# A graph network kernel on one core: the first seven gathers of the middle stage move to the end of the stage before it

## The chip, the cores and the metric

The kernel runs on one core of a Trainium2 chip. The metric is the device time of one execution in microseconds, as the median of several executions. A core has five engines with an instruction stream each: TensorE (PE, with its weight loads shown as PEld), VectorE (DVE), ScalarE (ACT), GpSimd (POOL) and SyncE (SP). They meet through semaphores: an instruction waits until a semaphore has reached a value, and raises another when it is done. A letter q behind an engine's name in the rows (POOLq) stands for instructions of its sequencer: waits, branches, loads of registers and the drain at the end of a stage.

## The reference, cut to what matters

A graph of 3125 nodes with 32 features and 50000 edges goes through an attention layer and then through a spline network: two spline convolutions that yield a shift for each node, and a last convolution with the edges' positions moved by those shifts. A spline convolution is

```
z = jnp.einsum('ni,kio->nko', x, W).reshape(N * K, Fout)
gathered = z[col[:, None] * K + idx]
msg = jnp.einsum('es,eso->eo', basis, gathered)
out = jax.ops.segment_sum(msg, row, num_segments=N)
deg = jax.ops.segment_sum(jnp.ones_like(msg[:, 0]), row, num_segments=N)
return out / jnp.maximum(deg, 1.0)[:, None] + b
...
h = jnp.ones((N, 1), x.dtype)
h = jax.nn.elu(spline_conv(h, row, col, basis, idx, stn1_w, stn1_b))
h = jax.nn.elu(spline_conv(h, row, col, basis, idx, stn2_w, stn2_b))
```

The first convolution, of ones, yields a table of 64 numbers for each node, `h1`. The second needs, for each edge, the row of `h1` of the edge's other node: that is what the moved gathers fetch.

## The kernel before

The program is five stages, each a block of its own with a program for each engine: a sort of the edges (`build_sort`), a send stage (`build_send`), a middle stage (`build_mid`), a stage on nodes (`build_nodes`) and a last stage (`build_last`). A block ends when every engine's sequencer has drained its engine and has met the others at a barrier. No engine begins the next stage before that; the barrier instructions carry the line of the `with` that opened the block (L789 for the send stage).

The edges lie in sections of 128 x 21 slots; there are 25 sections here, and each stage on edges loops over them. A section's 21 blocks of 128 slots go in three groups of seven (`GB` = 7, `NGR` = 3).

**Send stage.** In each section POOL issues 21 indirect DMAs (L899), each a scatter of 128 rows from the tile `load` to the table `drows` in memory, in three groups with a semaphore `sent[g]` each. PE and DVE accumulate the first convolution beside it. After the last section DVE finishes `h1` (L1061 to L1072, with an exponential on ACT, L935), and SP writes it to memory as `h1rows` (L872, semaphore `h1_out`). POOL waits last for all of its scatters (L907). ACT has copied the first section's node numbers into `next_index` (L749) just behind its first section of this stage.

**Middle stage.** Each engine first reads the number of sections into registers (L1185 to L1187, POOL at L1233). POOL then issues the 21 gathers of section 0 (L1242, `mid_rows` from `h1rows`, 128 rows each), clears `gacc` (L1246), and issues 21 gathers for each further section; a further section's group waits until ACT has copied its indices (`index_set`, L1253) and DVE has used the group's rows (`mixed_set`). For each group DVE builds basis weights (L1098, L1102), waits for the group's rows (`rows_in[g]`) and mixes them with one-hots into `mid_mixed` (L1113). PE sums a group by seven products (L1306), ACT copies the sums (L1280), and after the third group PE does 64 products with the weights (L1317). In the first half of the sections DVE also masks scores of a tile `drow` (L1420 to L1432) between the second and the third group, and PE turns them (L1328) between the first and the second. SP refills `drow` once it has been used (L1200). PE's records count two for each of these products.

Nothing is scheduled by a planner: the order on each engine is the order in which the code is written.

Of the kernel before, what the change touches and what calls it, by code (L numbers as in the profile page):

```python
# [9 lines left out]
U32 = mybir.dt.uint32  # L10
# [9 lines left out]
HID = 64  # L20
# [8 lines left out]
P = 128  # L29
# [3 lines left out]
GB, NGR = 7, 3  # L33
# [701 lines left out]
def keep_product_tiles(nc, ctx, k):  # L735
    def sb(name, shape, dt=F32):
        return ctx.enter_context(nc.sbuf_tensor(name, shape, dt))

    k.stack2 = sb("stack2", [P, HID])
    k.stack4 = sb("stack4", [P, FEAT])  # L740
    k.w = sb("w", [CN, HID, HID])
    k.slot = sb("next_slot", [P, BPC, SREC])
    k.index = [sb(f"next_index{g}", [P, GB], U32) for g in range(NGR)]


def first_indices(nc, k):

    for g in range(NGR):
        nc.scalar.copy(k.index[g][:, :], k.slot[:, g * GB:(g + 1) * GB, 1:2].bitcast(U32).rearrange("p b o -> p (b o)"))  # L749


def hat_weights(nc, link, k, pos, w, rise, fall, blocks):
# [33 lines left out]
def build_send(nc, a, k, slots_dram, drows_dram, h1_dram):  # L786


    with ExitStack() as ctx:  # L789
# [48 lines left out]
        exp_set = sem("exp_set")  # L838
# [37 lines left out]
        @block.gpsimd  # L876
        def _(pool):
            nc.gpsimd.iota(k.iota_j[:, :], pattern=[[1, NB]], base=0, channel_multiplier=0,
                           allow_small_or_imprecise_dtypes=True).then_inc(const_step, 1)
            nc.gpsimd.memset(k.bmask[:, :], 1.0).then_inc(const_step, 1)  # L880
            nc.gpsimd.memset(w1[:, :], 0.0).then_inc(const_step, 1)
            pool.wait_ge(const_step, 3)

            nc.gpsimd.affine_select(out=w1[:, HID:HID + 1], in_=w1[:, HID:HID + 1], compare_op=ALU.not_equal, fill=1.0,
                                    base=-K, pattern=[[0, 1]], channel_multiplier=1).then_inc(const_step, 1)
            nc.gpsimd.affine_select(out=k.bmask[:, :], in_=k.bmask[:, :], compare_op=ALU.is_ge, fill=0.0,
                                    base=0, pattern=[[-NB, BPC]], channel_multiplier=1).then_inc(const_step, 1)
            pool.wait_ge(const_step, 5)
            nc.gpsimd.affine_select(out=k.bmask[:, :], in_=k.bmask[:, :], compare_op=ALU.is_ge, fill=0.0,
                                    base=NB - 1, pattern=[[NB, BPC]], channel_multiplier=-1).then_inc(const_step, 1)  # L890
            sections = pool.value_load(k.sect_count[0:1, 0:1], min_val=NC, max_val=MAXSEC - 2)

            def send(s):
                for g in range(NGR):
                    pool.wait_ge(load_set, s * NGR + (g + 1))
                    pool.wait_ge(posd_set, s * NGR + (g + 1))
                    pool.nop(nofuse=True)
                    for b in range(GB):
                        nc.gpsimd.indirect_dma_start(  # L899
                            drows_dram[:, :], bass.IndirectOffsetOnAxis(ap=posd[g][:, b:b + 1], axis=0),  # L900
                            load[g][:, b, :], None, bounds_check=MAXSEC * SROWS - 1, oob_is_err=False)\
                            .then_inc(sent[g], 16)
            send(0)
            with pool.Fori(1, sections) as s:
                send(s)
            for g in range(NGR):
                pool.wait_ge(sent[g], sections * (GB * 16))  # L907

        @block.scalar
        def _(act):  # L910
            sections = act.value_load(k.sect_count[0:1, 0:1], min_val=NC, max_val=MAXSEC - 2)

            def section(s, first):
                act.wait_ge(ohT_done, s + 1)
                if not first:
                    act.wait_ge(spread_done, s * NGR)
                nc.scalar.copy(ohT[:, :], bank[0][0:CN, 0:P]).then_inc(ohT_set, 1)
                for g in range(NGR):
                    act.wait_ge(spread_done, s * NGR + (g + 1))
                    if not first:  # L920
                        act.wait_ge(sent[g], s * (GB * 16))
                    nc.scalar.copy(load[g][:, :, 0:TROW],  # L922
                                   bank[1 + g][:, 0:GB * TROW].rearrange("p (b f) -> p b f", b=GB)).then_inc(load_set, 1)
                act.wait_ge(t1_done, s + 1)
                if not first:
                    act.wait_ge(out1_done, s)
                nc.scalar.copy(t1[:, :], bank[4][0:K + 1, 0:CN]).then_inc(t1_set, 1)

            section(0, True)
            act.wait_ge(first_in, 16)  # L930
            first_indices(nc, k)
            with act.Fori(1, sections) as s:
                section(s, False)
            act.wait_ge(neg_set, 1)
            nc.scalar.activation(e1[:, :, :], e1[:, :, :], ACT.Exp).then_inc(exp_set, 1)  # L935
# [37 lines left out]
        def _(dve):  # L973
# [94 lines left out]
            link(nc.vector.tensor_scalar(e1[:, :, :], v1[:, :, :], 0.0, None, ALU.min))  # L1068
            dve.sem_inc(neg_set, 1)
            link(nc.vector.tensor_scalar(v1[:, :, :], v1[:, :, :], 0.0, None, ALU.max))  # L1070
            dve.wait_ge(exp_set, 1)
            link(nc.vector.scalar_tensor_tensor(v1[:, :, :], e1[:, :, :], -1.0, v1[:, :, :], ALU.add, ALU.add))  # L1072
            dve.sem_inc(h1_set, 1)

# [45 lines left out]
def build_mid(nc, a, k, slots_dram, drows_dram, h1_dram, acc, gacc):  # L1120


    with ExitStack() as ctx:
        def sb(name, shape, dt=F32):
            return ctx.enter_context(nc.sbuf_tensor(name, shape, dt))

        def sem(name):
            return ctx.enter_context(nc.semaphore(name))

        B2 = 2 * BPC  # L1130
        t = conv_tiles(nc, ctx, k, HID, "mid_")
        rows = [sb(f"mid_rows{g}", [P, GB, HID]) for g in range(NGR)]
        pos = sb("mid_pos", [P, BPC, DIM])

        drow = sb("drow", [P, B2, DREC])
# [14 lines left out]
        slot_in = sem("mid_slot_in")  # L1150
        slot_used = sem("mid_slot_used")
        index_set = sem("mid_index_set")
        rows_in = [sem(f"mid_rows_in{g}") for g in range(NGR)]
        mixed_set = sem("mid_mixed_set")
        sum_done = sem("mid_sum_done")
        sum_set = sem("mid_sum_set")
# [74 lines left out]
        @block.gpsimd  # L1231
        def _(pool):
            sections = pool.value_load(k.sect_count[0:1, 0:1], min_val=NC, max_val=MAXSEC - 2)  # L1233

            def fetch(s, first):
                for g in range(NGR):
                    if not first:
                        pool.wait_ge(index_set, s * NGR + (g + 1))
                        pool.wait_ge(mixed_set, s * NGR - (NGR - 1 - g))
                    pool.nop(nofuse=True)  # L1240
                    for b in range(GB):
                        nc.gpsimd.indirect_dma_start(  # L1242
                            rows[g][:, b, :], None, h1_dram[:, :],
                            bass.IndirectOffsetOnAxis(ap=t.index[g][:, b:b + 1], axis=0)).then_inc(rows_in[g], 16)
            fetch(0, True)
            nc.gpsimd.memset(gacc[:, :, :], 0.0).then_inc(gacc_clear, 1)  # L1246
            with pool.Fori(1, sections) as s:
                fetch(s, False)
# [870 lines left out]
```

## Time and profile before

| what | value |
|---|---|
| median of 3 executions | 3128.52 us (3128.14 to 3130.15) |
| the profiled execution's own time | 3130.76 us |
| its span, first to last instruction | 3128.8 us |
| PE, DVE, ACT, POOL busy | 60%, 56%, 17%, 64% of the span |
| gathers of the middle stage on POOL (L1242) | 525, mean 1010 ns |
| scatters of the send stage on POOL (L899) | 525, mean 1005 ns |

The span starts at the first instruction; all times in the rows count from there. The profiled execution's own time holds about 2 us more than its span, and lies 2.24 us above the median. The send stage ends and the middle stage begins near 1374 us; the middle stage ends near 2278 us. A row's idle time in brackets is that of the engine just before the instruction, with what ended it.

### The profile page before, as it was taken

Reading aid. Unit: us, or ns where it says so; the run is one execution under the profiler, and the core shown is the slowest. Engines: PE = TensorE matmul, PEld = TensorE weight load, DVE = VectorE, ACT = ScalarE, POOL = GpSimd, SP = SyncE. Lnnn points to the kernel's source line nnn. Section 1 sums busy time; section 2 is a strip of 40 time slices with the busy share of each in tenths; the row PEclk is TensorE's granted clock in tenths of the full one; section 3 lists DMA queues with packets and bytes.
Section 4 is the critical chain, followed back from the end, with each engine's and each line's share of the span. In section 5 each row is a group of like instructions: output and inputs, shape, how many; then the busy total and the mean of one; then the engine's idle time right before and its main releaser. Section 6 shows DMA issues by size and latency. Waiting matters only on the chain. (4 is left out here: it accounts for less than half of the span.)

```text
span 3128.8 us, 44495 instructions
## 1 busy us (share of the span) xinstructions
PE 1872.7 (60%) x12429; PEld 1422.4 (45%) x12429; DVE 1752.5 (56%) x5731; ACT 535.4 (17%) x1466; POOL 1992.7 (64%) x2002
## 2 busy tenths in 40 slices
PE   6210000424444444429999999999984566666666
PEld 5210000323444443325566567777753455455555
DVE  6987666433333333346666765666456666666664
ACT  1000000100000000012223223322211222222221
POOL 0277777767777777767665655666201777777774
PEclk9999999999999999999999999999955778777787
DMA  4622222010000000012121111112100111111111
GB/s 145 208 78 78 79 88 68 4 36 15 15 15 15 15 14 14 15 45 47 44 55 43 45 42 43 43 43 55 31 8 9 17 18 18 18 17 17 18 18 15
DMA packets 111352, 125.74 MB, mean 40 GB/s; under 512 B 56587, under 2 KB 86586, under 8 KB 111163
## 3 DMA queue, kind: packets, MB, share of 16 engines
q1 hardware_dynamic: 47796, 87.51, 9.1%
q0 software_dynamic: 62944, 36.28, 7.8%
q10 hardware_dynamic: 548, 1.29, 0.1%
q14 instruction: 47, 0.39, 0.0%
q8 instruction: 17, 0.28, 0.0%
HBM read 99.76 MB, written 27.73 MB: 41 GB/s over the span
## 5 line engine op out<-in xcount | busy, mean ns | idle before, releaser
L1242 POOL DMA_INDIRECT mid_rows<-h1rows,next_index x525 | 530.3, 1010 | 319.1 <-issue 165.8
L1896 POOL DMA_INDIRECT last_rows<-node,next_index x525 | 518.8, 988 | 295.4 <-issue 291.7
L899 POOL DMA_INDIRECT drows<-load,posd x525 | 527.7, 1005 | 168.3 <-issue 159.5
L443 POOL DMA_INDIRECT slots<-rec,srow x392 | 399.3, 1019 | 255.3 <-issue 255.3
L1317 PE MATMUL mid_bank<-mid_sums,w 125*64 125x126 f32 x3200 | 456.8, 470 | 7.4 <-ACT mid_sums L1280 7.4
L1958 PE MATMUL last_bank<-last_mixed,last_bas 128*125 128x192 f32 x1050 | 296.2, 458 | 243.4 <-DVEq L2038 243.4
L959 PE MATMUL send_bank<-oh,bas 128*126 128x6 f32 x1050 | 227.3, 356 | 314.8 <-DVE bas L1035 314.8
L1958 PEld LDWEIGHTS last_bank<-last_mixed,last_bas 128*125 128x125 f32 x1050 | 263.4, 275 | 274.4 <-issue 245.9
L1306 PE MATMUL mid_bank<-mid_mixed,mid_bas 128*125 128x384 f32 x1050 | 353.1, 492 | 53.3 <-DVEq L1411 53.3
L1317 PEld LDWEIGHTS mid_bank<-mid_sums,w 125*64 125x64 f32 x3200 | 320.5, 164 | 137.3 <-ACT mid_sums L1280 15.4
L959 PEld LDWEIGHTS send_bank<-oh,bas 128*126 128x126 f32 x1050 | 225.8, 336 | 332.4 <-issue 331.1
L1280 ACT COPY mid_sums<-mid_bank 125x384 f32<-125x384 f32 x525 | 251.6, 479 | 336.2 <-PE mid_bank L1306 334.8
L491 PE MATMUL sort_bank<-pg_hi,hist 75*128 75x7 bf16 x784 | 43.7, 168 | 402.6 <-DVEq L645 402.6
L1306 PEld LDWEIGHTS mid_bank<-mid_mixed,mid_bas 128*125 128x125 f32 x1050 | 195.6, 190 | 190.7 <-DVEq L1411 51.1
L1113 DVE TENSOR_TENSOR mid_mixed<-mid_oh,mid_rows 128x384 f32<-128x384 f32 x525 | 252.9, 551 | 24.8 <-DMA mid_rows<-h1rows,next_index 24.8
L1926 ACT COPY last_sums<-last_bank 125x192 f32<-125x192 f32 x525 | 167.6, 319 | 498.1 <-PE last_bank L1958 495.2
L491 PEld LDWEIGHTS sort_bank<-pg_hi,hist 75*128 75x128 bf16 x784 | 42.5, 104 | 405.1 <-DVEq L645 405.1
L551 DVE SCALAR_TENSOR_TENSOR blkrow<-blkrow,blk_g,ltri 128x128 f16<-128x128 f16 x728 | 200.9, 349 | 0.9
L1021 DVE COPY load<-slot 128x7 f32<-128x7 f32 x75 | 13.0, 173 | 320.9 <-DMA drows<-load,posd 320.9
L1970 PE MATMUL last_bank<-last_sums,w 125*32 125x126 f32 x1600 | 139.0, 531 | 10.2 <-ACT last_sums L1926 10.2
L1113 DVE TENSOR_TENSOR last_mixed<-last_oh,last_rows 128x384 f32<-128x384 f32 (+1 forms) x300 | 132.5, 504 | 2.6
L922 ACT COPY load<-send_bank 128x259 f32<-128x259 f32 x75 | 28.3, 377 | 493.9 <-DMA drows<-load,posd 425.8
(303 smaller groups left out, 2265.7 us busy)
## 6 DMA issues: line engine op xcount, KB each, us to landing
blkrow<-key_rows SPq DMA_DIRECT2D x28, 896.0 KB, 8.0
drow<-drows SPq DMA_DIRECT2D x26, 798.0 KB
lorow<-key_rows SPq DMA_DIRECT2D x28, 525.0 KB, 9.7
drows<-empty_d SPq DMA_DIRECT2D x1, 10773.0 KB, 55.9
drows<-load,posd POOLq DMA_INDIRECT x525, 2.2
mid_rows<-h1rows,next_index POOLq DMA_INDIRECT x525, 2.6
last_rows<-node,next_index POOLq DMA_INDIRECT x525, 2.5
slots<-rec,srow POOLq DMA_INDIRECT x392
```

Source lines behind the costliest of these rows:

```text
L443: nc.gpsimd.indirect_dma_start(slots_dram[:, :], bass.IndirectOffsetOnAxis(ap=srow[h][:, t:t + 1], axis=0), rec[h][:, t, :], None, bounds_ ...
L551: return nc.vector.scalar_tensor_tensor(row, row, block, ltri[:, :], ALU.is_equal, ALU.mult, accum_out=in_tile[k][:, t:t + 1])
L899: nc.gpsimd.indirect_dma_start(drows_dram[:, :], bass.IndirectOffsetOnAxis(ap=posd[g][:, b:b + 1], axis=0), load[g][:, b, :], None, bounds ...
L959: last = nc.tensor.matmul(bank[4][0:K + 1, b * NB:(b + 1) * NB], bas[g][:, b - g * GB, :], oh[:, b, :], start=True, stop=True)
L1113: last = nc.vector.tensor_tensor(t.mixed[g][:, b:b + n, :, :], t.oh[:, g * GB + b:g * GB + b + n, :].unsqueeze(3).to_broadcast([P, n, NB, ...
L1242: nc.gpsimd.indirect_dma_start(rows[g][:, b, :], None, h1_dram[:, :], bass.IndirectOffsetOnAxis(ap=t.index[g][:, b:b + 1], axis=0)).then_i ...
L1280: nc.scalar.copy(t.sums[:, b * NB:(b + 1) * NB, :].rearrange("k n f -> k (n f)"), bank[b % 3][0:K, 0:NB * HID]).then_inc(sum_set, 1)
L1306: nc.tensor.matmul(bank[b % 3][0:K, 0:NB * HID], t.bas[g][:, b - g * GB, :], t.mixed[g][:, b - g * GB, :, :].rearrange("p j f -> p (j f)") ...
L1317: last = nc.tensor.matmul(bank[3][at:at + HID, 0:CN], k.w[0:K, i, :], t.sums[:, :, i], start=(i < 2), stop=(i >= HID - 2))
L1896: nc.gpsimd.indirect_dma_start(rows[g][:, b, :], None, node3_dram[:, :], bass.IndirectOffsetOnAxis(ap=t.index[g][:, b:b + 1], axis=0)).the ...
L1926: nc.scalar.copy(t.sums[:, b * NB:(b + 1) * NB, :].rearrange("k n f -> k (n f)"), bank[b % 3][0:K, 0:NB * FEAT]).then_inc(sum_set, 1)
L1958: nc.tensor.matmul(bank[b % 3][0:K, 0:NB * FEAT], t.bas[g][:, b - g * GB, :], t.mixed[g][:, b - g * GB, :, :].rearrange("p j f -> p (j f)" ...
```

## The change

The seven gathers of the first group of section 0 leave POOL's program of the middle stage and stand at the end of its program of the send stage, behind the last scatters and ahead of the wait for them. They wait for ACT's first indices (`exp_set`, which ACT now also raises there, so that DVE waits for 2 where it waited for 1) and for the table in memory (`h1_out`). Their tile and their semaphore are made once for all stages, since both stages use them. The middle stage's first fetch begins with the second group.

```
+    k.rows0 = sb("mid_rows0", [P, GB, HID])
+    k.rows0_in = ctx.enter_context(nc.semaphore("mid_rows_in0"))
...
-        nc.scalar.copy(k.index[g][:, :], k.slot[:, g * GB:(g + 1) * GB, 1:2].bitcast(U32).rearrange("p b o -> p (b o)"))
+        last = nc.scalar.copy(k.index[g][:, :], k.slot[:, g * GB:(g + 1) * GB, 1:2].bitcast(U32).rearrange("p b o -> p (b o)"))
+    return last
...
             with pool.Fori(1, sections) as s:
                 send(s)
+            pool.wait_ge(exp_set, 1)
+            pool.wait_ge(h1_out, 16)
+            pool.nop(nofuse=True)
+            for b in range(GB):
+                nc.gpsimd.indirect_dma_start(
+                    k.rows0[:, b, :], None, h1_dram[:, :],
+                    bass.IndirectOffsetOnAxis(ap=k.index[0][:, b:b + 1], axis=0)).then_inc(k.rows0_in, 16)
             for g in range(NGR):
                 pool.wait_ge(sent[g], sections * (GB * 16))
...
-            first_indices(nc, k)
+            first_indices(nc, k).then_inc(exp_set, 1)
...
-            dve.wait_ge(exp_set, 1)
+            dve.wait_ge(exp_set, 2)
...
-        rows = [sb(f"mid_rows{g}", [P, GB, HID]) for g in range(NGR)]
+        rows = [k.rows0] + [sb(f"mid_rows{g}", [P, GB, HID]) for g in range(1, NGR)]
...
-        rows_in = [sem(f"mid_rows_in{g}") for g in range(NGR)]
+        rows_in = [k.rows0_in] + [sem(f"mid_rows_in{g}") for g in range(1, NGR)]
...
-                for g in range(NGR):
+                for g in range(1 if first else 0, NGR):
```

On POOL, at the end of the send stage, before the change (the last group of the loop over sections, the loop's end, the wait for the scatters, the leave of the block and the entry of the next):

```order
L899 DMA drows<-load,posd 1123584x38 [waits load_set,posd_set]
L899 DMA drows<-load,posd 1123584x38 x6
L904 REGISTER_ALU
L904 COMPARE_AND_BRANCH
L907 REGISTER_ALU
L789 UNCONDITIONAL_BRANCH [waits sent2,sent1,sent0]
L1231 UNCONDITIONAL_BRANCH [waits barrier_Pool_Activation_PE_DVE_SP_gather]
```

The same place after the change, whose lines are numbered ten or fewer higher:

```order
L902 DMA drows<-load,posd 1123584x38 [waits load_set,posd_set]
L902 DMA drows<-load,posd 1123584x38 x6
L907 REGISTER_ALU
L907 COMPARE_AND_BRANCH
L913 DMA mid_rows<-h1rows,next_index 128x64 [waits exp_set,h1_out]
L913 DMA mid_rows<-h1rows,next_index 128x64 x6
L917 REGISTER_ALU
L792 UNCONDITIONAL_BRANCH [waits sent2,sent1,sent0]
L1241 UNCONDITIONAL_BRANCH [waits barrier_Pool_Activation_PE_DVE_SP_gather]
```

Seven gathers now stand between the last scatter and the waits for the scatters and at the barrier.

On POOL, at the beginning of the middle stage, before the change (the count of sections, section 0, the clearing, and the loop's first group):

```order
L1233 TENSOR_LOAD sect_count
L1233 ISA x2
L1242 DMA mid_rows<-h1rows,next_index 128x64 x21
L1246 MEMSET gacc 33x12600
L1247 UNCONDITIONAL_BRANCH
L1247 ISA
```

The same place after the change:

```order
L1243 TENSOR_LOAD sect_count
L1243 ISA x2
L1252 DMA mid_rows<-h1rows,next_index 128x64 x14
L1256 MEMSET gacc 33x12600
L1257 UNCONDITIONAL_BRANCH
L1257 ISA
```

Fourteen gathers are left there of 21; everything behind them keeps its order.

## Rows read from the trace of the kernel before

**Rows 1.** Windows view of section 1's third sums and of a later section.

```profile
core 0: us, PE busy (x) PEld busy (x) DVE busy (x) ACT busy (x) POOL busy (x), PEclk, DMA share, GB/s
1448.10:1451.80 3.70, 3.70 (x7) 2.02 (x8) 1.74 (x4) 0.96 (x2) 2.83 (x3) 0.55 0.14 27
1488.70:1522.20 33.50, 32.93 (x180) 20.85 (x180) 22.09 (x53) 10.51 (x25) 21.14 (x22) 1.00 0.20 48
```

**Rows 2.** Timeline of PE, sections 0 and 1: start, us, [idle before and releaser].

```profile
1389.32 7.03 PE L1306 MATMUL mid_bank<-mid_mixed,mid_bas 128*125 128x384 f32 x14 [48.80 <-DVEq L1411]
1401.34 1.97 PE L1328 MATMUL mid_bank<-ident,masked_el 128*126 128x128 f32 x8 [4.99 <-DVEq L1437]
1403.11 5.19 PE L1306 MATMUL mid_bank<-mid_mixed,mid_bas 128*125 128x384 f32 x14
1409.84 4.78 PE L1306 MATMUL mid_bank<-mid_mixed,mid_bas 128*125 128x384 f32 x14 [1.54 <-DVEq L1411]
1415.19 18.29 PE L1317 MATMUL mid_bank<-mid_sums,w 125*64 125x126 f32 x128 [0.57 <-ACT mid_sums L1280]
...
1439.54 1.09 PE L1328 MATMUL mid_bank<-ident,masked_el 128*126 128x128 f32 x8 [1.35 <-DVEq L1437]
...
1448.09 6.47 PE L1306 MATMUL mid_bank<-mid_mixed,mid_bas 128*125 128x384 f32 x14 [2.94 <-DVEq L1411]
1455.12 18.38 PE L1317 MATMUL mid_bank<-mid_sums,w 125*64 125x126 f32 x128 [0.57 <-ACT mid_sums L1280]
```

**Rows 3.** Timeline of DVE: its first instruction, then mixes of sections 0 and 1.

```profile
1376.33 0.29 DVE L1398 TENSOR_TENSOR mid_oh<-iota_j,next_slot 128x126 f32<-128x126 f32 x1 [25.84 <-issue]
...
1385.77 3.44 DVE L1113 TENSOR_TENSOR mid_mixed<-mid_oh,mid_rows 128x384 f32<-128x384 f32 x7 [1.22 <-DMA mid_rows<-h1rows,next_index]
...
1395.06 3.38 DVE L1113 TENSOR_TENSOR mid_mixed<-mid_oh,mid_rows 128x384 f32<-128x384 f32 x7 [4.11 <-DMA mid_rows<-h1rows,next_index]
...
1406.36 3.37 DVE L1113 TENSOR_TENSOR mid_mixed<-mid_oh,mid_rows 128x384 f32<-128x384 f32 x7 [3.28 <-DMA mid_rows<-h1rows,next_index]
...
1444.53 3.37 DVE L1113 TENSOR_TENSOR mid_mixed<-mid_oh,mid_rows 128x384 f32<-128x384 f32 x7 [3.26 <-DMA mid_rows<-h1rows,next_index]
```

**Rows 4.** Timeline of POOL around the change.

```profile
1363.16 0.97 POOL L899 DMA_INDIRECT drows<-load,posd  x1 [0.30 <-issue]
1375.70 0.99 POOL L1242 DMA_INDIRECT mid_rows<-h1rows,next_index  x1 [11.57 <-issue]
...
1384.56 0.94 POOL L1242 DMA_INDIRECT mid_rows<-h1rows,next_index  x1 [0.30 <-issue]
...
1401.84 0.94 POOL L1242 DMA_INDIRECT mid_rows<-h1rows,next_index  x1 [0.30 <-issue]
1402.78 10.62 POOL L1246 MEMSET gacc<- 33x12600 f32 x1
...
1440.03 0.95 POOL L1242 DMA_INDIRECT mid_rows<-h1rows,next_index  x1 [0.30 <-issue]
```

**Rows 5.** View of line L907, POOL's wait for its scatters: count, ns min/median/max, start.

```profile
L907 POOLq EVENT_SEMAPHORE  x1: 43/43/43, 1365.3 to 1365.3; - x1
```

**Rows 6.** View of line L789, the end of the send stage, same columns.

```profile
L789 DVEq DRAIN  x1: 10/10/10, 1350.6 to 1350.6; - x1
L789 SPq COMPARE_BRANCH  x1: 41/41/41, 1356.5 to 1356.5; - x1
...
L789 POOLq DRAIN  x1: 8638/8638/8638, 1365.5 to 1365.5; - x1
```

**Rows 7.** The same of POOL's drains at the ends of sort, middle and last stage.

```profile
L232 POOLq DRAIN  x1: 4644/4644/4644, 662.2 to 662.2; - x1
L1123 POOLq DRAIN  x1: 23437/23437/23437, 2209.4 to 2209.4; - x1
L1821 POOLq DRAIN  x1: 23973/23973/23973, 3077.6 to 3077.6; - x1
```

**Rows 8.** Timeline of POOL: the last indirect DMA of those three stages.

```profile
659.82 0.97 POOL L443 DMA_INDIRECT slots<-rec,srow  x1 [0.30 <-issue]
...
2223.22 0.94 POOL L1242 DMA_INDIRECT mid_rows<-h1rows,next_index  x1 [0.30 <-issue]
...
3091.97 0.95 POOL L1896 DMA_INDIRECT last_rows<-node,next_index  x1 [0.31 <-issue]
```

## Prediction

> **What bounds the kernel now.** I read the views from the far end of the change backwards, to see for whom the moved gathers matter. The windows view shows that a later section of the middle stage, 33.5 us long, has PE busy for 32.93 us [rows 1]: there PE sets the pace, and whatever fetches rows only has to keep up. So the time of the middle stage is the moment at which PE comes into that state, and the rest follows it at a fixed distance. PE's timeline shows the moment. In section 0 it waits for DVE in front of almost everything, and in section 1 it still stands 1.35 us before the turn and 2.94 us before the third sums, which start at 1448.09; the products of section 1 start at 1455.12 [rows 2], and from then on PE hardly stops.
>
> The third sums of section 1 wait for DVE's mix, and DVE's timeline says what that waited for: the mix at 1444.53 stood 3.26 us for its rows, a DMA [rows 3]. The last gather of that section was issued at 1440.03, and POOL's timeline back from there is one unbroken line: gathers 0.30 us apart, the clearing of `gacc` (10.62 us), the gathers of section 0, and the first of them at 1375.70 [rows 4]. From the stage's entry to the third mix of section 1 POOL is the bound. A microsecond that POOL wins on this line is a microsecond of the kernel, unless another engine becomes late.
>
> **The end of the send stage.** Ahead of 1375.70 POOL stands 11.57 us [rows 4]. The last scatter is issued from 1363.16 to 1364.13. The wait for the scatters passes at 1365.3 [rows 5], so 1.4 us after that issue (with the branch, the drain starts at 1365.5). Then comes a drain of POOL, 8.64 us, to 1374.14 [rows 6], then barrier and counters, 1.56 us more to the first gather. All other engines wait for this: DVE's drain was done at 1350.6, SP had the table's write behind it at 1356.5 [rows 6], and DVE's first instruction ended an idle time of 25.84 us [rows 3].
>
> **What the change does, step by step.** The seven gathers need the indices, copied a whole stage earlier, and the table, whose write had landed when SP passed its wait at 1356.5 [rows 6]. POOL is busy with scatters until 1364.13, so this wait has 7.6 us of cover and costs nothing; without the cover, each microsecond by which the write came later would be one on POOL's line. The first gather follows the last scatter by the usual 0.30 us, at 1364.43. Seven gathers took 1384.56 - 1375.70 = 8.86 us [rows 4], so the seventh is issued by 1364.43 + 8.86 - 0.30 = 1372.99. Meanwhile the scatters land, and the wait for them finds them done.
>
> The drain now stands behind gathers. What it costs there no row shows, but four ends of stages bound it. In the middle and the last stage the sequencer reached its drain while gathers were still to be issued: 2209.4 + 23.44 = 2232.8, and the last gather's issue ended at 2224.2, 8.6 us earlier; 3077.6 + 23.97 = 3101.6, against 3092.9, 8.7 us (these starts are given to 0.1 us) [rows 7, 8]. At the send stage's end it took 8.64 us from its own start [rows 6], at the sort's end 4.64 us [rows 7], with the last scatter issued until 660.79 [rows 8]. So the drain counts from the later of its own start and the last issue. I take 8.64 us, as at three ends of four and both that follow gathers; the lower bound is 4.64, and as the upper one I allow the same step of 4.0 us once more, 12.64, since no row has a stage that ends with scatters and gathers mixed.
>
> By 8.64 the drain ends at 1381.63, and the first remaining gather is issued 1.56 us later, at 1383.2. It is the eighth of the section, which before was issued at 1384.56 [rows 4]. **The gain on POOL's line is 1.4 us.** Said in another way: drain, barrier and 21 gathers are all still there; what went is the 1.4 us in which POOL stood for the scatters' landing, now covered by gathers. By the drain's bounds the gain would be 5.4 us or a loss of 2.6 us.
>
> The Trainium skill ("VectorE: DVE Perf Modes", section "The DRAIN you can't avoid") says that the drains of a program's frame are constant at about 12 ns, on all five engines. DVE's 10 ns agree with it, POOL's 8638 ns do not [rows 6]. If the changed kernel's drain were of that kind, the gain would be 1.4 + 8.6 = 10.0 us; I go by the rows.
>
> **What becomes later.** The barrier moves from 1374.1 to 1381.6, so every other engine starts the stage 7.5 us later. Is there room? DVE was ready for its first mix 1.22 us before the rows, at 1384.55; it now comes there at 1392.05 and finds the rows, 6.3 us after the old 1385.77. It was ready for the second mix at 1395.06 - 4.11 = 1390.95, now 1397.25; the rows would be there at 1393.7, so the mix is 2.2 us later than before. For the third it was ready at 1403.08, now 1405.3, with rows at 1405.0 at the latest: 1.1 us earlier than 1406.36 [rows 3]. PE: the turn 2.2 us later, 1403.5; the second sums follow it by 1.77 us and take 5.19, to 1410.5; the third sums then start 0.7 us late and the products at 1415.9 instead of 1415.19 [rows 2]. From these products to the third sums of section 1 PE needs 1448.09 - 1415.19 less its two waits of 1.35 and 2.94, that is 28.6 us, so it is ready at 1444.5. The rows let it start at 1448.09 - 1.4 = 1446.7. It still waits 2.2 us, and POOL's line holds.
>
> Nothing else costs: the added rise of `exp_set` happens a stage ahead of DVE's wait, the tile's new place changes no instruction, and the clearing of `gacc` shifts with its line. One size is loose: over 1448.10 to 1451.80 the granted clock was 0.55, part of it thus at 1.2 instead of 2.4 GHz, after PE had stood 2.94 us [rows 1, 2]; these sums took 6.47 us where others took 4.78. If the shorter wait spares that, 1.7 us more are won.
>
> **Sum.** The profiled execution took 3130.76 us with a span of 3128.8. Less 1.4 it would be 3129.4. Its own time lies 2.24 above the median of the runs, so against 3128.52 I forecast 3127.1 us, 0.04% less. A measurement of this kernel can tell about 0.2%, 6.3 us, from no change; the gain is well inside.
>
> **Rivals.**
> 1. *A shorter drain, 4.64 us as after the sort.* For it: the row exists. Against it: both drains behind gathers are 8.6 to 8.7. Everything moves 4.0 us earlier: 3123.1 us. Chance 0.08.
> 2. *The drain runs beside the gathers*, from 1365.5, so that the barrier opens at 1374.1 as before with seven gathers already issued. POOL's line wins 8.86 us, and DVE and PE keep up, since they start as early as now: 3119.7 us. For it: DVE's drain of 10 ns, behind DVE's work of microseconds [rows 6]. (The Trainium skill's page "VectorE: DVE Perf Modes", as cited above, speaks for it too.) Against it: in two stages the drain began long before the last gather and ended 8.6 to 8.7 us behind it [rows 7, 8]. Chance 0.04.
> 3. *Slower: the late barrier decides.* If all of the 6.3 us of the first mix reach the products of section 0, they start at 1421.5, PE is ready for section 1's third sums at 1450.1 instead of 1448.09, and the kernel takes 2.0 us more: 3130.5 us. It decides as soon as those products start after 1446.7 - 28.6 = 1418.1, and it loses from 1419.5. For it: my margin is 2.2 us only. Against it: DVE has 4.11 and 3.28 us of waits ahead of the mixes to absorb it. Chance 0.10.
> 4. *A longer drain, 12.64 us:* a loss of 2.6 us, 3131.1. No row speaks for it but the step between sort and send. Chance 0.06.
> 5. *It changes nothing:* the gathers wait in POOL's sequencer until the scatters are done, so that they begin after 1365.3; then the 1.4 us are not saved, 3128.5 us. Against it: in the trace POOL's work is issued ahead of later waits without a gap. Chance 0.10.
>
> My forecast, with the clock's loose 1.7 us, keeps 0.60; 0.02 is left for what I have not thought of. The range must leave out no more than 0.2: it reaches from the short drain, 3123.1, to the long one, 3131.1, and these ends also cover the runs' own spread of 2 us; only rival 2 and the unknown lie outside. Faster by over 0.2% takes rival 2 and a little of the unknown, 0.05; slower by over 0.2% has no mechanism in these rows, 0.03; the rest, 0.92, is within 0.2%.
>
> **What would show it.** Right: seven gathers on POOL from about 1364.4 to 1373.0 with no gap behind the scatters; POOL's drain ending 8.64 us behind the last of them, near 1381.6; DVE's first instruction near 1383.8; the first mix without a wait for rows, the third mix of section 1 still with one; section 1's products near 1453.7. Wrong: a drain that ends near 1374 or 1377.6 or past 1383; a gap between scatters and gathers; or a third mix of section 1 that no longer waits for a DMA, with PE's third sums following its turn without a stop: then DVE and PE have taken over and the gain on POOL's line is lost.

## The result, and the profile after

The changed kernel takes 3133.64 us (median of 22 runs, 3130.18 to 3136.13), the kernel before in the same comparison 3127.92 us (22 runs, 3124.81 to 3132.67). The ratio is 1.0018, with a 95% interval of 1.0011 to 1.0024: slower by 5.7 us, above the forecast's range. The change is small, just under 0.2%, but the interval leaves out 1. The span of the profiled execution is 3131.6 us.

The end of the send stage itself moves by some us between executions: the last scatter starts at 1363.16 in the profile of before [rows 4] and at 1359.87 in that of after. So times are counted below from the start of the last scatter, called S.

POOL's timeline around the change, to be read beside [rows 4]:

```profile
1359.87 0.97 POOL L902 DMA_INDIRECT drows<-load,posd  x1 [0.30 <-issue]
1361.15 0.99 POOL L913 DMA_INDIRECT mid_rows<-h1rows,next_index  x1 [0.31 <-issue]
...
1368.70 0.94 POOL L913 DMA_INDIRECT mid_rows<-h1rows,next_index  x1 [0.30 <-issue]
1380.35 0.94 POOL L1252 DMA_INDIRECT mid_rows<-h1rows,next_index  x1 [10.70 <-issue]
...
1398.65 10.62 POOL L1256 MEMSET gacc<- 33x12600 f32 x1
```

View of line L792, the end of the send stage (count, ns min/median/max, start), beside [rows 6]:

```profile
L792 POOLq DRAIN  x1: 16656/16656/16656, 1362.2 to 1362.2; - x1
```

The seven gathers follow the scatters with the usual gap. The drain is entered by the sequencer at 1362.2, while they are still being issued, and ends at 1378.9. The eighth gather starts at S + 20.48; before, it started at S + 21.40. POOL's line has gained 0.9 us of the 1.4 forecast.

DVE's timeline of section 0, beside [rows 3]:

```profile
1381.04 0.29 DVE L1408 TENSOR_TENSOR mid_oh<-iota_j,next_slot 128x126 f32<-128x126 f32 x1 [33.81 <-issue]
...
1389.17 3.36 DVE L1123 TENSOR_TENSOR mid_mixed<-mid_oh,mid_rows 128x384 f32<-128x384 f32 x7
...
1394.17 3.36 DVE L1123 TENSOR_TENSOR mid_mixed<-mid_oh,mid_rows 128x384 f32<-128x384 f32 x7
1397.68 0.49 DVE L1430 TENSOR_TENSOR ohd<-iota_j,drow 128x252 f32<-128x252 f32 x1
1398.20 11.22 DVE L1438 TENSOR_SCALAR pen<-ohd 128x252 f32<-128x252 f32 x1
1409.46 1.88 DVE L1442 TENSOR_TENSOR masked_el<-pen,drow 128x264 f32<-128x264 f32 x4
...
1413.10 3.36 DVE L1123 TENSOR_TENSOR mid_mixed<-mid_oh,mid_rows 128x384 f32<-128x384 f32 x7
```

One row is out of proportion. The tensor_scalar that makes `pen` out of `ohd` takes 11.22 us. It ends at 1409.42, and POOL's clearing of `gacc`, which starts at 1398.65, ends at 1409.27. The view of that line over all 13 sections that mask has this one as its longest; by the timeline the other twelve take 0.29 to 0.31 us:

```profile
L1438 DVE TENSOR_SCALAR pen<-ohd x13: 292/298/11220, 1398.2 to 1801.8; 128x252 f32<-128x252 f32 x13
```

In the kernel before, the same instruction stood at 1399.03 and was done 3.46 us ahead of the clearing at 1402.78 [rows 4]:

```profile
1399.03 0.29 DVE L1428 TENSOR_SCALAR pen<-ohd 128x252 f32<-128x252 f32 x1
```

PE's timeline of sections 0 to 2, beside [rows 2]:

```profile
1411.45 1.97 PE L1338 MATMUL mid_bank<-ident,masked_el 128*126 128x128 f32 x8 [12.05 <-DVEq L1447]
...
1424.93 18.29 PE L1327 MATMUL mid_bank<-mid_sums,w 125*64 125x126 f32 x128 [0.57 <-ACT mid_sums L1290]
...
1458.40 18.29 PE L1327 MATMUL mid_bank<-mid_sums,w 125*64 125x126 f32 x128 [0.57 <-ACT mid_sums L1290]
...
1491.87 18.34 PE L1327 MATMUL mid_bank<-mid_sums,w 125*64 125x126 f32 x128 [0.57 <-ACT mid_sums L1290]
```

PE waits 12.05 us for the masked scores. The products of section 0 start at S + 65.06 instead of S + 52.03, 13.0 us later. The next products follow after 33.47 us, PE's own pace, where before they followed after 39.93 with PE's waits between; so 6.5 us come back, and section 1's products start at S + 98.53 instead of S + 91.96. These 6.6 us, between one profiled execution of each kernel, stand beside the 5.7 us between the medians.

### The profile page after: what moved, and what is told of

Its sections match the earlier page's. It is cut to its first block and busy times, and to the rows that moved or that the text cites. A ratio compares the mean times of both kernels' runs of the same rounds, so it can differ in the third digit from the quotient of the medians.

```text
span 3131.6 us, 44496 instructions
## 1 busy us (share of the span) xinstructions
PE 1869.2 (60%) x12429; PEld 1427.1 (46%) x12429; DVE 1761.0 (56%) x5731; ACT 533.9 (17%) x1466; POOL 1996.6 (64%) x2002
## 3 DMA queue, kind: packets, MB, share of 16 engines
q10 hardware_dynamic: 548, 1.29, 0.1%
## 5 line engine op out<-in xcount | busy, mean ns | idle before, releaser
L2038 DVE TENSOR_TENSOR last_pos<-moved,last_rows 128x21 f32<-128x21 f32 x75 | 14.6, 194 | 174.5 <-DMA last_rows<-node,next_index 174.5
```

## The experiments

Two theories. **A, the meeting:** the moved barrier makes DVE later and POOL's line earlier, so that `pen`'s tensor_scalar now falls on POOL's clearing, and an operation of this form stands still while the clearing runs. **B, the late barrier:** DVE starts section 0 too late by itself (rival 3), or something else in the change costs, such as the shared tile or the semaphores; the long `pen` is then a symptom.

The table gives each kernel's time beside that of before on the same chip, and from its profile the start of the products of sections 0 and 1, less the start of the last scatter.

| kernel | us | before | ratio, interval | section 0 | section 1 | long `pen` |
|---|---|---|---|---|---|---|
| before | 3127.92 | | | S+52.0 | S+92.0 | |
| after | 3133.64 | 3127.92 | 1.0018 (1.0011 to 1.0024) | S+65.1 | S+98.5 | section 0 |
| 1 after, two inputs | 3128.36 | 3129.54 | 0.9998 (0.9989 to 1.0008) | S+51.5 | S+93.2 | |
| 2 before, two inputs | 3128.86 | 3129.54 | 1.0001 (0.9992 to 1.0010) | S+52.2 | S+90.8 | |
| 3 after, clearing late | 3122.81 | 3129.54 | 0.9979 (0.9970 to 0.9988) | S+51.4 | S+84.9 | |
| 4 before, clearing late | 3122.64 | 3129.54 | 0.9977 (0.9968 to 0.9986) | S+52.1 | S+85.5 | |
| 5 before, DVE late | 3135.00 | 3128.36 | 1.0024 (1.0015 to 1.0033) | S+66.1 | S+99.5 | section 0 |
| 6 after, both clearings late | 3128.12 | 3128.36 | 1.0000 (0.9991 to 1.0009) | S+53.2 | S+92.5 | section 1 |
| 7 before, both clearings late | 3128.23 | 3128.36 | 1.0001 (0.9992 to 1.0010) | S+52.2 | S+93.6 | section 1 |
| 8 three gathers moved | 3127.52 | 3128.36 | 0.9998 (0.9989 to 1.0007) | S+52.7 | S+93.2 | |
| 9 after, 6 and 1 together | 3121.99 | 3129.16 | 0.9976 (0.9967 to 0.9985) | S+53.0 | S+86.5 | |
| 10 before, 7 and 2 together | 3122.80 | 3129.16 | 0.9980 (0.9971 to 0.9989) | S+52.2 | S+85.8 | |
| 11 gathers not moved | 3128.43 | 3129.16 | 0.9999 (0.9990 to 1.0008) | S+51.9 | S+90.2 | |
| 12 gathers behind the wait | 3137.92 | 3129.16 | 1.0026 (1.0016 to 1.0036) | S+66.1 | S+99.7 | section 0 |

The section 1 column follows the time: each kernel's distance from before's S + 92.0 agrees with its change in time to within 2.4 us. A profile shows one execution, and kernels 2 and 11, in which nothing on this line was changed, lie at 90.8 and 90.2.

### 1 and 2: the penalty in another form

```
-                link(nc.vector.tensor_scalar(pen[:, :, :], ohd[:, :, :], -1.0, BIG, ALU.add, ALU.mult))
+                link(nc.vector.scalar_tensor_tensor(pen[:, :, :], ohd[:, :, :], -1.0, k.pieces[:, 0:1, 0:1].to_broadcast([P, B2, NB]),
+                                                    ALU.add, ALU.mult))
```

The constant comes from a tile instead of the instruction; work and place are the same.

> The changed kernel, with the penalty `pen` formed by an instruction with two tensors as inputs (scalar_tensor_tensor with a broadcast constant) in place of tensor_scalar. Theory A, the penalty's tensor_scalar is held for as long as GpSimd clears gacc, because the two meet after the change: the other form of the instruction, at the same place and time, is not held; it takes some 0.4 us beside the clearing, products of section 0 come 10.8 us earlier, and section 1 is paced by the rows again. With POOL's line 0.9 us shorter than before, about 3127 us. Theory B, the barrier that opens 8 us later is what costs, and the penalty waits for something that the later start brings (its tile, the table's load): the form changes nothing, about 3133.6 us, and the instruction still takes 11 us. Theory C, both: the hold goes, but the late start costs 2 us, about 3130 us.

> Control for the run before it: the kernel before with the same other form of the penalty. There the penalty was done 3.4 us before the clearing began, so all theories expect no change, 3128 us within 2, with the penalty about 0.4 us instead of 0.3.

Timelines of DVE and POOL in kernel 1:

```profile
1399.19 0.42 DVE L1438 SCALAR_TENSOR_TENSOR pen<-ohd,pieces 128x252 f32<-128x252 f32 x1
...
1399.66 10.62 POOL L1256 MEMSET gacc<- 33x12600 f32 x1
```

The two rows stand as in the changed kernel, 0.47 us apart (there 0.45), and in this form `pen` takes 0.42 us. By its row it is done 0.05 us ahead of the clearing; kernels 9 and 10 below show the form inside the clearing. The loss is gone: 0.9998, against 1.0018. DVE starts as late as in the changed kernel (S + 21.18, there S + 21.17), so theory B's late barrier isn't the cause. On the kernel before, the form changes nothing (1.0001). And without the loss the moved gathers are worth nothing that can be measured; the 3127 us of theory A had counted the 0.9 us on POOL's line as won.

Where did POOL's 0.9 us go? In kernel 1 the last gather of section 1 is issued at S + 75.83, 1.0 us earlier than before (S + 76.87), but its rows are used later. Timelines of POOL, SP, DVE and PE:

```profile
1436.67 0.94 POOL L1252 DMA_INDIRECT mid_rows<-h1rows,next_index  x1 [0.30 <-issue]
...
1436.88 0.38 SPq L1210 DMA_DIRECT2D drow<-drows  x1
...
1442.76 3.39 DVE L1123 TENSOR_TENSOR mid_mixed<-mid_oh,mid_rows 128x384 f32<-128x384 f32 x7 [4.42 <-DMA mid_rows<-h1rows,next_index]
...
1446.33 7.13 PE L1316 MATMUL mid_bank<-mid_mixed,mid_bas 128*125 128x384 f32 x14 [4.09 <-DVEq L1421]
```

The mix waits until 6.1 us after that gather's issue; before it was 4.5 us, 1444.53 less 1440.03 [rows 3, 4]. In kernel 8 it is 6.1 us as well. SP's refill of `drow`, 798 KB, starts 0.2 us behind the gather. In sections 0 and 1 of all kernels, mixes that waited for rows began 2.4 to 2.8 us behind the start of the last gather's issue where no refill was near (once 3.6, in kernel 5, where that issue took 2.1 us), and 4.3 to 6.1 us behind it where one began within 0.7 us; so the refill may delay the rows, but no kernel here separates the two. Nor does the refill's place explain the difference of 1.6 us: it began 0.2 us ahead of the gather in the kernel before, and 0.2 us behind it in kernel 2, where the mix came after 5.0 us.

The late rows cost twice. PE's third sums of section 1, which had waited 4.09 us for the mix, took 7.13 us, at a granted clock of 0.50, that is 1.2 GHz, from 1446.33 to 1450.00 (windows view). In kernels 2 and 11 they had waited 2.98 and 3.04 us and took 4.78 us, at a clock of 1.00, 2.4 GHz; in the kernel before they had waited 2.94 us and took 6.47 [rows 2], so the length of the wait alone does not decide it.

### 3 and 4: the clearing behind section 1's gathers

```
             fetch(0, True)
+            fetch(1, False)
             nc.gpsimd.memset(gacc[:, :, :], 0.0).then_inc(gacc_clear, 1)
-            with pool.Fori(1, sections) as s:
+            with pool.Fori(2, sections) as s:
```

> The changed kernel with the clearing of gacc behind the gathers of section 1 on GpSimd instead of ahead of them. Theory A: the penalty of section 0 is not held (0.3 us), POOL's line is 10.6 us shorter, so that TensorE paces from section 0 on; what is left of the change is the late barrier, which now costs: section 0's products about 2 us later than in the kernel before with the same edit, so about 3123.7 us. Theory B, the late barrier alone costs the 5.7 us: it stays 5.7 us slower than the kernel before with the same edit.

> The kernel before with the clearing of gacc behind the gathers of section 1. All theories: rows no longer pace section 1, TensorE runs from section 0's products (at 1415.2 us as before) without a stop, section 1's products follow 33.5 us later instead of 39.9, so 6.4 us less, about 3121.6 us, unless the later clearing holds VectorE in section 1 or 2 for more than the 11 us that it has to spare in a section.

With the clearing out of the way of section 0, `pen` takes 0.29 us in both, and PE no longer stops between the products of the two sections (33.46 us in both). Both kernels beat the kernel before by 0.2%. The clearing's 10.6 us had stood on the line that bounds the start of the stage, as POOL's 21 gathers of section 1 waited for it. Between the two there is no difference: the moved gathers give nothing here either, and the 2 us that kernel 3 was expected to lose to the late barrier do not show (section 0 at S + 51.4, against S + 52.1).

### 5: the meeting without a moved gather

```
                 dve.wait_ge(drow_in, s * 16 + 16)
+                if s_first:
+                    for b in range(GB):
+                        nc.vector.tensor_tensor(t.mixed[2][:, b:b + 1, :, :], t.oh[:, b:b + 1, :].unsqueeze(3).to_broadcast([P, 1, NB, HID]),
+                                                t.mixed[1][:, b:b + 1, :, :], ALU.mult)
+                    nc.vector.tensor_tensor(t.bas[2][:, :, :], t.bas[1][:, :, :], t.bas[1][:, :, :], ALU.mult)
                 link(one_hot_d())
```

Eight products on DVE whose results are overwritten, 4.4 us in all, push `pen` onto the clearing in the kernel before.

> The kernel before, with eight extra VectorE instructions in section 0 alone, ahead of the one-hot of the second load (tensor_tensor into tiles that are overwritten afterwards, about 4.3 us): no gather is moved and no barrier is later, but the penalty's tensor_scalar now comes at about 1403.4 us, just after the start of the clearing of gacc (1402.8). Theory A (the clearing holds it): the penalty takes about 10 us, to 1413.4, section 0's products come near 1429 instead of 1415.2, section 1 runs without a stop behind them, and the kernel takes about 7 us more, 3135 to 3136 us. Rival (a late VectorE alone): the 4.3 us vanish in the 3.3 us wait before the third mix and in TensorE's waits of section 1, so 3128 to 3130 us, and the penalty takes 0.3 us. The one-hot ahead of it, a tensor_tensor beside the clearing, should take its 0.4 us by both.

Timelines of DVE, POOL and PE:

```profile
1401.43 0.42 DVE L1420 TENSOR_TENSOR ohd<-iota_j,drow 128x252 f32<-128x252 f32 x1
1401.88 11.21 DVE L1433 TENSOR_SCALAR pen<-ohd 128x252 f32<-128x252 f32 x1
...
1402.32 10.62 POOL L1246 MEMSET gacc<- 33x12600 f32 x1
...
1415.12 1.97 PE L1328 MATMUL mid_bank<-ident,masked_el 128*126 128x128 f32 x8 [20.77 <-DVEq L1442]
```

The same 11.2 us and nearly the same loss, 1.0024, with every gather where it was. It takes neither a moved gather nor a later barrier.

### 6 and 7, 9 and 10: a meeting in another place, and none

Here DVE's clearings of `acc` and `m_el` move behind the third mix of section 0 as well, which was to give DVE 2.7 us more room:

```
                 front(s, first, link)
-                if first:
-                    nc.vector.memset(acc[:, :, :], 0.0)
-                    nc.vector.memset(m_el[:, :, :], -BIG).then_inc(init_step, 1)
-                    dve.wait_ge(init_step, 1)
...
                 mix(s, 2, None if first else s * BPC, link)
+                if first:
+                    nc.vector.memset(acc[:, :, :], 0.0)
+                    nc.vector.memset(m_el[:, :, :], -BIG).then_inc(init_step, 1)
+                    dve.wait_ge(init_step, 1)
```

> The changed kernel with the clearing of gacc behind section 1's gathers and VectorE's clearing of acc and m_el (2.8 us, ahead of the first mix) behind the third mix of section 0. With the moved gathers landed, section 0 is paced by VectorE from the barrier on, so these 2.8 us come off the path: section 0's products about 2.8 us earlier than with the late clearing of gacc alone, 3120 us, below both kernels.

> Control: the kernel before with the same two clearings late. There the first mix waits for its rows, so VectorE's 2.8 us were already spare: no more than the late clearing of gacc gave, 3122.6 us.

Both missed: they cost all that kernels 3 and 4 had won. Timelines of DVE and POOL in section 1 of kernel 6:

```profile
1427.58 10.96 DVE L1439 TENSOR_SCALAR pen<-ohd 128x252 f32<-128x252 f32 x1
...
1427.71 10.69 POOL L1257 MEMSET gacc<- 33x12600 f32 x1
```

The late clearing now falls on section 1's `pen`, which is held for 10.96 us (10.92 in kernel 7). In kernels 3 and 4 that `pen` had been done 3.1 us ahead of it. I had made the same mistake a second time. Kernels 9 and 10 add the edit of kernels 1 and 2 to these and change nothing else:

> The changed kernel with both edits at once: the clearing of gacc behind section 1's gathers, DVE's two clearings behind the third mix of section 0, and the penalty as an operation with two inputs. If the hold of the penalty is what kept the version before from its gain, section 1's penalty takes about 0.42 us beside the clearing instead of 10.96, and section 1's products start some 4 to 5 us earlier counted from the last scatter (near S + 87): 3122 to 3124 us. Rival: the late clearing costs by its own 10.7 us on GpSimd's line, whatever VectorE does; then it stays at 3128.

> The same two edits on the kernel before, without the moved gathers. By the hold: 3122 to 3124 us, about as the clearing's move alone gave (3122.6), since there no penalty was held. By the rival: 3128. If the moved gathers are worth 0.9 us by themselves, this one is about 1 us above its twin, which five rounds can hardly tell.

Timelines of DVE and POOL in section 1 of kernel 9:

```profile
1428.27 0.42 DVE L1439 SCALAR_TENSOR_TENSOR pen<-ohd,pieces 128x252 f32<-128x252 f32 x1
...
1428.40 10.73 POOL L1257 MEMSET gacc<- 33x12600 f32 x1
```

The rows stand 0.13 us apart as in kernel 6, and `pen` takes 0.42 us. In kernel 10 `pen` lies wholly inside the clearing, and takes as long:

```profile
1428.94 0.42 DVE L1429 SCALAR_TENSOR_TENSOR pen<-ohd,pieces 128x252 f32<-128x252 f32 x1
...
1428.62 10.69 POOL L1247 MEMSET gacc<- 33x12600 f32 x1
```

Both kernels come to 3122 to 3123 us. The meeting and its loss are switched on by the form, on both schedules.

### 8, 11 and 12: other parts of the change

Kernel 8 moves only the first three gathers:

```
-            for b in range(GB):
+            for b in range(3):
...
-                for g in range(1 if first else 0, NGR):
+                for g in range(NGR):
...
-                    for b in range(GB):
+                    for b in range(3 if first and g == 0 else 0, GB):
```

> Only the first three gathers at the end of the send stage, the other eighteen in the middle stage: it tells what the drain counts from. Counted from the last scatter's issue at 0, the third gather's issue ends at 4.8 and the drain starts at 2.4. If the drain ends 8.64 us after the last issue (as forecast), it takes 11.1 us and the fourth gather is issued at 14.8; if 9.2 us after it (as in the changed kernel), 11.7 us and 15.4; if it lasts 0.65 us and a multiple of 4.0 us from its own start, 12.65 us and 16.4, as early as in the kernel before. Time by all three: the penalty is well ahead of the clearing, 3127 to 3129 us.

View of line L792 and POOL's timeline in kernel 8:

```profile
L792 POOLq DRAIN  x1: 11326/11326/11326, 1363.5 to 1363.5; - x1
```

```profile
1361.18 0.97 POOL L902 DMA_INDIRECT drows<-load,posd  x1 [0.30 <-issue]
...
1365.01 0.94 POOL L913 DMA_INDIRECT mid_rows<-h1rows,next_index  x1 [0.30 <-issue]
1376.33 0.94 POOL L1252 DMA_INDIRECT mid_rows<-h1rows,next_index  x1 [10.38 <-issue]
```

The fourth gather starts at S + 15.15, where before it started at S + 16.40: 1.25 us won on POOL's line. The drain ends at 1374.8, 8.9 us behind the third gather's issue (1365.95), between the two figures that were expected, and the steps of 4.0 us are out. DVE is less late, `pen` is done 3.4 us ahead of the clearing, and the time is that of before.

Kernel 11 keeps the shared tile, the shared semaphore and the second rise of `exp_set`, and puts the gathers back:

```
-            pool.wait_ge(exp_set, 1)
-            pool.wait_ge(h1_out, 16)
-            pool.nop(nofuse=True)
-            for b in range(GB):
-                nc.gpsimd.indirect_dma_start(
...
-                for g in range(1 if first else 0, NGR):
+                for g in range(NGR):
```

> The changed kernel's shared tile, shared semaphore and second rise of exp_set, with the seven gathers back in the middle stage. If only the gathers' place matters, the time is that of the kernel before, 3128 us, with the penalty 3 us ahead of the clearing and 0.3 us long. If the tile's place or the semaphores had a part in the loss, it lies above that, up to 3134.

It comes to 0.9999: the rest of the change costs nothing that can be measured. Kernel 12 has the changed kernel's gathers behind POOL's wait for the scatters:

```
+            for g in range(NGR):
+                pool.wait_ge(sent[g], sections * (GB * 16))
             for b in range(GB):
                 nc.gpsimd.indirect_dma_start(
...
-            for g in range(NGR):
-                pool.wait_ge(sent[g], sections * (GB * 16))
```

> All seven gathers moved, but behind the wait for the scatters: the first gather at about S + 2.6 instead of S + 1.3 (S: start of the last scatter), drain and barrier 1.4 us later than in the changed kernel, the first gather of the middle stage near S + 21.9 and so 0.5 us later than the same gather of the kernel before. VectorE and GpSimd move by the same 1.4 us, so the penalty meets the clearing again: held for about 11 us, products of section 0 near S + 66.4, 3134 to 3136 us. If the meeting were a matter of a few tenths that the order of the waits decides, the penalty could slip through, and the time would be near 3129.

Timelines of POOL and DVE in kernel 12:

```profile
1359.89 0.97 POOL L902 DMA_INDIRECT drows<-load,posd  x1 [0.30 <-issue]
1362.86 0.99 POOL L915 DMA_INDIRECT mid_rows<-h1rows,next_index  x1 [1.99 <-issue]
...
1382.07 0.94 POOL L1252 DMA_INDIRECT mid_rows<-h1rows,next_index  x1 [10.71 <-issue]
...
1400.37 10.62 POOL L1256 MEMSET gacc<- 33x12600 f32 x1
...
1399.92 11.22 DVE L1438 TENSOR_SCALAR pen<-ohd 128x252 f32<-128x252 f32 x1
```

POOL stands 1.99 us for the scatters, the first gather left in the middle stage starts at S + 22.18, 1.7 us later than in the changed kernel, and `pen` meets the clearing at the same distance. Its 3137.9 us lie above the 3134 to 3136 expected. Its ratio, 1.0026, can't be told from the changed kernel's by their intervals; the profile's 99.7 against 98.5 speaks for a loss of about a microsecond more.

## Why the prediction was wrong, point by point

**The bound was right for the kernel before.** PE's own pace sets the middle stage, and the moment at which section 1's products start goes with the time, in all the kernels of the table. In the changed kernel POOL's line no longer bounds that moment: the third mix of section 1 still waits 2.98 us for its rows, as was forecast, but PE is so late that its sums follow each other without a stop.

**The moved gathers, right.** They follow the scatters without a gap, and the wait for the table costs nothing. The first is issued at 1361.15, before the wait for the scatters passes at 1362.0 (view of line L917), so rival 5 is out.

**The drain, nearly right.** It counts from the last issue: 8.64 us were forecast and 9.2 us came (1378.9 less 1369.64), with 8.9 behind three gathers. Why it is longer than the 8.6 to 8.7 us of [rows 7, 8] is not shown. That is why the gain on POOL's line is 0.9 and not 1.4 us. Rival 1's 4.64, rival 4's 12.64 and rival 2's drain beside the gathers are out. The rule cited at rival 2, of drains of about 12 ns in a program's frame on all five engines (the Trainium skill, "VectorE: DVE Perf Modes", section "The DRAIN you can't avoid"), does not carry over to POOL at the end of this stage: its drain took 16.66 us from its start and is 9.2 us even from the last issue, while DVE's took 10 ns.

**The other engines, right up to the second mix.** The prediction put DVE's first mix 6.3 us later and the second 2.2; from S they came at 29.30 and 34.30, against 22.61 and 31.90 before, 6.7 and 2.4 later.

**The step that failed** reads "Nothing else costs: ... the clearing of `gacc` shifts with its line." The clearing did shift with POOL's line, 1.4 us earlier by the forecast, from 1402.78 to 1401.4. And DVE's work behind the second mix shifts with that mix, 2.2 us later: `pen` from 1399.03 to 1401.2, so that it would end at 1401.5. The forecast's own numbers thus closed the 3.46 us between the two rows to nothing. I had followed the engines' waits for each other, where DVE and POOL share nothing at this place, and had not laid the two rows beside each other. In the trace they came 0.45 us apart, at S + 38.33 and S + 38.78.

**What it costs.** `pen` takes 10.9 us longer (11.22 instead of 0.29). PE's products of section 0 start 13.0 us later instead of 0.7; 6.5 come back, most of it from PE's waits of [rows 2], 4.3 us, and the slow sums of [rows 1], 1.7 us. Rival 3 had the right condition, section 0's products past 1419.5, that is S + 56.3; but it had DVE's late start as the cause, and so the price of 2.0 us. Kernel 1, which starts as late, shows that this alone reaches S + 51.5.

**A second step failed apart from the meeting:** "A microsecond that POOL wins on this line is a microsecond of the kernel, unless another engine becomes late." The forecast let the rows of section 1's third group land as long behind their gather as before. Kernels 1 and 8, without a held `pen`, issue that gather 1.0 and 1.4 us earlier (S + 75.83 and S + 75.51), but use its rows after 6.1 us instead of 4.5, and take the time of the kernel before. What delays the rows stays open. The 1.7 us of the loose clock don't hang on the length of PE's wait alone either, as kernels 2 and 11 show above.

**The mechanism.** What the runs show: a tensor_scalar with a tile and two constants stands still until the clearing's end (after, kernels 5, 6, 7 and 12; 10.9 to 11.2 us), the same work in the form with two tiles does not (kernels 9 and 10 inside the clearing, kernel 1 close ahead of it; 0.42 us), nor do DVE's mixes beside the clearing in the kernel before (3.37 us at 1406.36 [rows 3]). One input is not enough to be held: a tensor_reduce that reads one tile, `top` from PE's `mid_bank`, takes 1.29 us for two at 1409.97, beside the clearing in the kernel before, and as much in section 1 without it. Gathers do not hold a tensor_scalar: in the changed kernel section 1's `pen`, at 1433.98, lies within the row of one (timelines of DVE and POOL):

```profile
1433.98 0.30 DVE L1438 TENSOR_SCALAR pen<-ohd 128x252 f32<-128x252 f32 x1
...
1433.94 0.95 POOL L1252 DMA_INDIRECT mid_rows<-h1rows,next_index  x1 [0.30 <-issue]
```

That both engines reach the memory through one pair of ports, taken as a lock for a whole instruction by one on GpSimd or by one on VectorE in a fast mode, which a tensor_scalar can enter, while a VectorE operation with two inputs in this memory only collides with a GpSimd operation that reads it, is what the Trainium skill says ("SBUF — State Buffer", section "Who interferes with whom"). The forms that were held and those that were not agree with it. No run here shows the ports themselves, and one thing differs: the page gives the lock to the one that issues first, but in each of the five meetings `pen`'s row begins 0.13 to 0.45 us ahead of the clearing's, and the clearing runs its usual 10.6 to 10.7 us. In three of them (after, kernels 5 and 12) a `pen` of the usual 0.29 us would even have been done about 0.15 us ahead of the clearing's row. Either the clearing takes its hold ahead of the start that its row shows, or the order of the rows doesn't decide; that stays open.

**What the change is worth without the meeting.** In three pairs (kernels 1 and 2, 3 and 4, 9 and 10) the moved gathers make -0.5, +0.2 and -0.8 us, all within the scatter. The 0.9 us on POOL's line exist, but the wait for the rows varies by more (4.5 and 6.1 us).

## What to carry to other kernels

When a change moves one engine later and another earlier, lay the two engines' rows of the stretch beside each other and look at what will run at the same time, also where no semaphore joins them: a long clearing on GpSimd and a short tensor_scalar on VectorE are such a pair. Either write the short one in a form with two tiles (0.13 us longer here, 10.9 won), or put the clearing where nothing waits for the engine, and look there for a new meeting, as kernels 6 and 7 show; the second also took the clearing off the bounding line here, and both kernels then beat the kernel before by 0.2%. A gain on one line of about a microsecond is not worth a barrier that comes 8 us later on all the others, unless their slack has been counted for shared resources too.

## What was not expected of the hardware

- A tensor_scalar of 0.29 us took 10.9 to 11.2 us beside a GpSimd memset of 10.6 us, though its row began up to 0.45 us before the memset's; done 3.1 us ahead of the memset it was free. What lies between was not tried.
- GpSimd's drain at the end of a stage, reached while gathers are still to be issued, ends a nearly fixed time behind the last issue: 8.6 to 8.7 us at the ends of the middle and the last stage, 8.9 us with three gathers behind the send stage's scatters, 9.2 us with seven. With no gather there it took 8.64 us from its own start.
